# Two-layer pre-norm transformer on eight cores: 47 TensorE fillers in place of 72, and the first half of x loaded as two token tiles

## The chip, the cores and the metric

One Trainium2 chip, eight cores. Each core computes one sequence of 512 tokens with 256 features; the cores exchange nothing. The metric is the device time in microseconds of the slowest core, over one execution of the whole program. The kernel before: 185.7 us, median of three runs (185.15 to 185.71).

## What is computed

```python
x = x + L0_attn(_layernorm(x), gamma, beta, w_qkv)      # 16 heads of 16, causal softmax
x = x + L0_ffn(_layernorm(x), w_gate, w_up, w_down)     # silu(gate) * up; x, h and weights through fp4 per block of 16
x = x + L1_attn(_layernorm(x), Wq, bq, Wk, bk, Wv, bv, Wo, bo)   # causal, window of 64
x = x + L1_ffn(_layernorm(x), w_gate, w_up, w_down)     # integer weights / 127
```

## The kernel before

The 512 tokens of a core are two halves of 256, each of two token tiles of 128. An attention half is called i = 0 to 3 (0 and 1 in the first layer, 2 and 3 in the second), an MLP half i = 1 to 4. Products in fp32 are made of three passes over a high and a low part of each operand (`PASSES`), so a tile is written as `xT_h` and `xT_l`.

The order of the work is a table written out by hand, `ORDERS`: for each engine a list of steps such as `tp.0.1` (half 0, token tile 1), which that engine goes through in this order. A function for each engine turns a step into instructions, with a wait on a semaphore for everything the step needs. A step can thus start only when those before it on its engine have been issued, and when its own waits are over.

`warm.N@B` in PE's list is no step: `read_orders` hangs it on the step behind it, and `keep_warm` (L776 to L783) issues N matmuls of a bf16 identity, 128x512, into bank B, whose result nobody reads. They are the fillers. They wait for nothing but the last reader of bank B, and the first ones for the constants of POOL.

The steps of the opening, by engine:
- SP: `xload.0` (both tiles of the first half of x in one transfer, L616), `wload.0` (first piece of the MLP weights; waits for `x_loaded0`, L648), `xload.1`, `wload.1`, then the copies of q and k into rows.
- ACT loads `affine` and the two chunks of w_qkv, rounds them into the high part (`w0.0`, `w0.1`, L1038), and writes constants into the rows tiles in between.
- DVE: two memsets of the rows tiles (`kpad`, L1284), then for tile 0 and tile 1 the statistics (`st`, L1243), their aggregate (`ag`, L1248) and the variance (`ln.0.t.0`, L1221); then the normalised tiles (`ln.0.t.1`, L1225) with `w0.0` (low part of the weights, L1234) between them; then `tp.0.0` and `tp.0.1` (scaling by gamma and beta, L1293), `w0.1`, and the low parts of xT (L1299). After these come the statistics of the second half (`st.1.1`) and the fp4 steps of the first weight piece (`wq.0.*`, L574 to L594).
- POOL: `ln.0.0.0` and `ln.0.1.0` (the power of -1/2, L710), `masks.2` (seven selects of `band_q`, L658), `qpad.0.1` (memset, L692), `ln.1.1.0`, `wq.0.3` (L586, L587), `ln.1.0.0`, `masks.3` (six selects of `band_k`), `wq.0.7` (L597).
- PE: fillers, `tp.0.0` (two transposes of normalised tile 0, L801), fillers, `tp.0.1`, fillers, `qk.0.0`, `v.0`, `qk.0.1` (twelve matmuls each, L817 and L832), fillers and `tp.1.1`, `tp.1.0`, fillers, `max.0.0.0` (first scores, L850), and further on `wt.0.0` (transposes of the first weight piece, L981), which waits for `wq.0.7`.

The wait of DVE's `st` on the load of x is at L1240; `increments` and `RAISES` name what a step raises, from which the waited values are counted.

Of the kernel before, what the change touches and what calls it, by code (L numbers as in the profile page):

```python
# [34 lines left out]
P = 128  # L35
# [84 lines left out]
def width(step):  # L120
# [8 lines left out]

ORDERS = {  # L130
    "PE": """
warm.32@0 tp.0.0@4 warm.7@0 tp.0.1@1 warm.9@0 qk.0.0@0 v.0@4 qk.0.1@2 warm.2@3 tp.1.1@7 warm.1@3 tp.1.0@4 warm.6@3
max.0.0.0@1 max.0.0.1@5 max.0.1.0@2 max.0.1.1@0 wt.0.0@3 wt.0.1@7 negmax.0.0@6 max.0.2.0@5 max.0.2.1@2 negmax.0.1@4
qk.1.0@1 max.0.3.0@4 negmax.0.2@0 qk.1.1@5 exp.0.0.0@6 exp.0.0.1@2 max.0.3.1@0 wt.1.0@3 exp.0.1.0@6 max.1.0.0@3
max.1.0.1@1 pv.0.0.0@5 pv.0.0.1 wt.1.1@6 exp.0.2.0@3 exp.0.1.1@7 max.1.0.2@5 max.1.0.3@0 out.0.0@4 pv.0.1.0@3 pv.0.1.1
negmax.0.3@7 exp.0.2.1@6 wt.2.0@5 out.0.1@3 negmax.1.0@2 wt.2.1@7 max.1.1.0@0 max.1.1.1@5 pv.0.2.0@2 pv.0.2.1
max.1.1.2@3 exp.0.3.0@0 out.0.2@5 exp.0.3.1@2 max.1.1.3@3 max.1.2.0@6 v.1@1 pv.0.3.0@2 pv.0.3.1 wt.3.0@3 max.1.2.1@6
negmax.1.1@5 exp.1.0.0@0 out.0.3@4 max.1.2.2@2 exp.1.0.2@6 exp.1.0.1@4 max.1.2.3@0 wt.3.1@3 exp.1.0.3@2 max.1.3.0@6
# [150 lines left out]
def increments(step):  # L289

    kind, i = step[0], step[1]
    par = step[2] % 2 if kind == "negmax" else 0
    if kind == "pv":
        return {"pv_done": 1, "oT_ready": 1} if step[3] == key_tiles(i)[-1] else {"pv_done": 1}
    if kind == "out":
        return {"oT_tok": 1, "o_ready": 1, **({"x_att": 1} if att(i)[0] == 0 else {})}
    if kind == "dc":
        return {"dc_done": 1, **({"x_ffn": T} if step[2] == IC1 - 1 else {})}
    if kind == "dn":
        return {"dn_ps": 1, **({"x_ffn": 1} if step[2] % 2 else {})}  # L300
    if kind == "qk":
        return {"qk_ps": 1, "qk_hi": 1, "qk_ready": 1}
    return {
        "xload": {f"x_loaded{i % 2}": 16},
        "w0": {"w0_hi": 1, "w0_lo": 1},
        "st": {"stats": 1},
        "ag": {"mean": 1},
        "ln": ({"moments": 1, "rstd": 1}, {"xh_ready": 1})[step[3] if kind == "ln" else 0],
        "stF": {"statsF": 1},
        "agF": {"meanF": 1},  # L310
        "lnF": ({"momentsF": 1, "rstdF": 1}, {"xhF_ready": 1})[step[3] if kind == "lnF" else 0],
        "rcp": {"sums_in": 1},
# [12 lines left out]
        "wo": {"wo_ps": 1, "x_wo": 1},
        "xq": ({"qx_max": 1}, {"qx_floor": 1}, {"qx1": 1}, {"qx2": 1}, {"qx_unit": 1}, {"qx_sum": 1}, {"qx3": 1},
               {"xq_ready": 1})[step[3] if kind == "xq" else 0],
        "tpF": {"xTF_ps": 1, "xTF_hi": 1, "xTF_ready": 1},
        "u": {"gu_ps": 1, "tanh_ready": 1, "h_ready": 1, **({} if kind == "u" and whole_silu(step) else {"act_ready": 1})},
        "hq": ({"qh_max": 1}, {"qh_floor": 1}, {"qh1": 1}, {"qh2": 1}, {"qh_unit": 1}, {"qh_sum": 1}, {"qh3": 1},  # L330
               {"hq_ready": 1})[step[3] if kind == "hq" else 0],
        "hT": {"hT_ps": 1, "hT_hi": 1, "hT_ready": 1},
        "c": {"gu_ps": 1, "tanh_ready": 1, "g_ready": 1},
        "h1": {"h1_hi": 1, "h1_ready": 1},
        "wload": {f"w_first{i}" if i < 2 else f"w_loaded{i % 2}": 16},
        "wq": ({"wq_max": 1}, {"wq_floor": 1}, {"wq1": 1}, {"wq2": 1}, {"wq_unit": 1}, {"wq_sum": 1}, {"wq3": 1},
# [61 lines left out]
def two_layers(nc, d, out):  # L398
# [13 lines left out]
    def at(name, step, k=None):  # L412

        return sems[name], pr.after(name, step, k)

    ctx = ExitStack()
    with ctx:
# [46 lines left out]
        qk = [sb(f"qk{c}", [P, 4, HS], F32R) for c in range(2)]  # L464
# [24 lines left out]
        xres = [tokens("xres0"), tokens("xres1")]  # L489
# [56 lines left out]
        sems = {n: signal(n) for n in names}  # L546
# [63 lines left out]
        def _(sp):  # L610

            begun = set()
            for step in pr.orders["SP"]:
                kind, i = step[0], step[1]
                if kind == "xload":
                    sp.dma_start(xres[i], d["x"][i * HS:(i + 1) * HS, :].rearrange("(t p) e -> p t e", p=P))\  # L616
                      .then_inc(sems[f"x_loaded{i}"], 16)
                elif kind == "rows":
# [17 lines left out]
                elif kind == "negmax":  # L636
                    g = step[2]
                    sp.wait_ge(*at("nm_round", step))
                    sp.dma_start(q_rows[att(i)[1]][g // 2][KX - 1:KX, heads_of(g), :].bitcast(F32), nm[g % 2][:, :].bitcast(F32))\
                      .then_inc(sems[f"nm_in{g % 2}"], 16)  # L640
                elif kind == "store":
                    s = ffn(i)[1]
                    for t in range(T):
                        sp.wait_ge(*at("x_ffn", ("dc", i, IC1 - 1), t + 1))
                        sp.dma_start(out[(s * T + t) * P:(s * T + t + 1) * P, :], xres[s][:, t, :]).then_inc(sems["stored"], 16)
                elif kind == "wload":
                    if i == 0:
# [563 lines left out]
        def _(dve):  # L1211
# [15 lines left out]
            for step in pr.orders["DVE"]:  # L1227
                kind, i = step[0], step[1]
# [285 lines left out]
```

## Time and profile before

| | |
|---|---|
| median of three runs | 185.7 us (185.15, 185.70, 185.71) |
| the profiled execution | 184.62 us |
| its span on the slowest core (core 1) | 182.8 us; all cores 180.7 to 182.8 |
| busy | PE 94%, DVE 79%, ACT 61%, POOL 52% |
| fillers (L781) | 72 matmuls, 19.2 us busy |

A span is the time from a core's first instruction to its last; the execution's time has about 1.8 us more around it. A timeline row gives start and duration of one or several merged instructions, engine, line, what is written from what, the count, and in brackets how long the engine stood before it and what released it. PEld is the loading of weights into TensorE, which goes beside its matmuls.

### The profile page before, as it was taken

The numbers are of one execution on the slowest core, as the hardware profiler recorded it, in microseconds if no ns is written. First come the engines' busy times: TensorE is split into PE (matmuls) and PEld (weight loads), VectorE is DVE, ScalarE is ACT, GpSimd is POOL, SyncE is SP. The second block draws the span as 40 slices with busy tenths as digits, with TensorE's granted clock in tenths as the row PEclk, the third lists the DMA queues.
The fourth block names the chain that finished last, engine by engine and source line by source line (L and its number), as shares of the span: only waits on it lengthen the run. The fifth ranks groups of instructions, "written<-read, shape, count | busy, mean of one in ns | idle before, by whom it ended". The sixth has DMA issues, their size and how long they took to land.

```text
span 182.8 us, 4291 instructions; the slowest of 8 cores (180.7 to 182.8 us)
## 1 busy us (share of the span) xinstructions
PE 172.6 (94%) x1502; PEld 143.2 (78%) x1502; DVE 143.9 (79%) x326; ACT 110.8 (61%) x213; POOL 95.1 (52%) x136
## 2 busy tenths in 40 slices
PE   5998989999999999999799899899999999999993
PEld 1356669977777669878399798899898989899992
DVE  6819997999999987858989999898175585289783
ACT  5725927796797698796267354146635535654860
POOL 6681878557699858989998865235000011002000
PEclk9999999999999999999999999999999999999998
DMA  5830475557702000620000105705554000000011
GB/s 99 236 125 0 130 198 109 135 137 208 240 5 80 4 0 1 242 106 4 4 0 17 41 0 143 204 4 123 134 155 116 3 4 1 5 0 4 0 57 57
DMA packets 11860, 14.30 MB, mean 78 GB/s; under 512 B 1280, under 2 KB 10688, under 8 KB 11840
## 3 DMA queue, kind: packets, MB, share of 16 engines
q1 hardware_dynamic: 8960, 8.20, 16.2%
q10 hardware_dynamic: 1824, 3.48, 7.4%
q0 software_dynamic: 1056, 2.36, 4.1%
q8 instruction: 12, 0.20, 0.5%
q14 instruction: 8, 0.07, 0.1%
HBM read 7.15 MB, written 0.52 MB: 42 GB/s over the span
## 4 chain that ended last, share of the span: by engine, by line
PE 75%; POOL 8%; DVE 8%; issue 3%; DMA 2%; ACT 1%; SPq 0%; DVEq 0%; POOLq 0%; ACTq 0%
PE ps L923 9%; PE ps L1015 6%; PE ps L889 6%; PE ps L781 6%; PE ps L850 5%; PE ps L970 4%; PE ps L817 4%; PE ps L898 4%; PE ps L858 4%; PE ps L853 3%; PE ps L894 3%; PE ps L1028 3%; PE ps L981 2%; DMA rows<-qk 2%; PE ps L903 2%
## 5 line engine op out<-in xcount | busy, mean ns | idle before, releaser
L1335 DVE TENSOR_REDUCE negm<-ps 128x4 f32<-128x768 f32 (+4 forms) x40 | 39.3, 1000 | 6.0 <-PE ps L858 4.2
L1108 ACT ACTIVATE work<-ps 128x1024 f32<-128x1024 f32 (+3 forms) x40 | 32.3, 831 | 10.7 <-PE ps L898 6.7
L710 POOL TENSOR_TENSOR ln_rs<-ln_ve,neg_half 128x1 f32<-128x1 f32 x16 | 10.0, 626 | 50.1 <-DVE ln_ve L1221 49.7
L597 POOL TENSOR_TENSOR work<-work,q_neg 128x768 f32<-128x768 f32 (+4 forms) x18 | 17.8, 992 | 12.5 <-DVE work L594 11.4
L781 PE MATMUL ps<-identb 128*128 128x512 bf16 x72 | 19.2, 420 | 2.2 <-POOLq L665 2.2
L1038 ACT ACTIVATE work<-ps 128x256 f32<-128x256 f32 (+3 forms) x34 | 14.3, 434 | 10.7 <-PE ps L923 5.8
L587 POOL TENSOR_TENSOR work<-work,q_maxima 128x768 f32<-128x768 f32 (+4 forms) x18 | 17.8, 991 | 0.0
L923 PE MATMUL ps<-work 128*32 128x256 f32 (+3 forms) x352 | 17.0, 321 | 0.0
L781 PEld LDWEIGHTS ps<-identb 128*128 128x128 bf16 x72 | 7.5, 107 | 11.1 <-issue 3.3
L850 PE MATMUL ps<-rows 127*128 127x128 f32 (+3 forms) x64 | 15.9, 359 | 0.3 <-POOLq L690 0.3
L889 PE MATMUL ps<-rows 128*128 128x256 f32 (+1 forms) x96 | 15.9, 292 | 0.0
L591 DVE SCALAR_TENSOR_TENSOR work<-work 128x768 f32<-128x768 f32 (+4 forms) x18 | 13.1, 730 | 2.3 <-ACT work L1172 1.2
L898 PE MATMUL ps<-rows 128*128 128x192 f32 (+2 forms) x80 | 14.1, 302 | 0.0
L858 PE MATMUL ps<-rows 127*128 127x128 f32 (+1 forms) x64 | 13.6, 331 | 0.0
L594 DVE SCALAR_TENSOR_TENSOR work<-work 128x768 f32<-128x768 f32 (+4 forms) x18 | 13.3, 748 | 0.1
L889 PEld LDWEIGHTS ps<-rows 128*128 128x128 f32 x96 | 12.7, 190 | 0.8 <-issue 0.6
L898 PEld LDWEIGHTS ps<-rows 128*128 128x128 f32 x80 | 12.7, 194 | 0.0
L923 PEld LDWEIGHTS ps<-work 128*32 128x32 f32 x352 | 8.9, 109 | 4.6 <-issue 0.7
L1015 PE MATMUL ps<-xTF_h,w_first 128*128 128x256 f32 x48 | 12.0, 286 | 0.1
L858 PEld LDWEIGHTS ps<-rows 127*128 127x128 f32 x64 | 11.6, 195 | 0.1
L1015 PE MATMUL ps<-xTF_l,w_first 128*128 128x256 f32 x48 | 11.7, 279 | 0.0
L853 PE MATMUL ps<-band_q,identb 128*128 128x384 bf16 x32 | 10.7, 335 | 0.8 <-DMA rows<-qk 0.7
(153 smaller groups left out, 492.5 us busy)
## 6 DMA issues: line engine op xcount, KB each, us to landing
rows<-qk SPq DMA_DIRECT2D x48, 128.0 KB, 2.7
w_first<-in_w_gu POOLq DMA_DIRECT2D x1, 1536.0 KB, 9.2
work<-in_w_att ACTq DMA_DIRECT2D x2, 512.0 KB, 4.9
work<-in_w_qkv ACTq DMA_DIRECT2D x2, 384.0 KB, 6.1
work<-in_w_gu SPq DMA_DIRECT2D x2, 384.0 KB, 6.2
w_gu_h<-in_w_dn POOLq DMA_DIRECT2D x1, 768.0 KB, 6.1
work<-in_w_dn ACTq DMA_DIRECT2D x2, 352.0 KB, 4.4
work<-in_x SPq DMA_DIRECT2D x2, 256.0 KB, 4.6
```

The lines of the kernel that those rows point to most:

```text
L587: return eng.tensor_tensor(block_pairs(xn), block_pairs(xn), q_max[w][:, 0:n // 2, :].unsqueeze(3).to_broadcast([P, n // 2, 2, BLK]), ALU. ...
L597: return eng.tensor_tensor(blocks(dst), blocks(xn), per_block(q_neg[w], xn.shape[-1] // BLK), ALU.mult)
L781: pe.matmul(ps[:, bank, :], identb[:, :], repeated(identb, 4), start=True, stop=True, skip_group_check=True)
L850: pe.matmul(cols[:, m, :], q[0:KX - 1, j, q0:q0 + P], keys[0:KX - 1, j, 0:n], start=(m % per_bank == 0), stop=False, skip_group_check=True)
L853: pe.matmul(cols[:, m, :], identb[:, :], band_q[:, half:half + 2, :], start=True, stop=False, skip_group_check=True)
L858: last = pe.matmul(cols[:, m, (t + 1) * SPAN - (hi - lo):(t + 1) * SPAN], q[0:KX - 1, j, t * P:(t + 1) * P], keys[0:KX - 1, j, lo:hi], sta ...
L889: last = pe.matmul(cols[:, m, :], keys[:, j, tile * P:(tile + 1) * P], q[:, j, lo:HS], start=(m % per_bank == 0), stop=(final and not diag ...
L898: last = pe.matmul(cols[:, m, o0:o0 + hi - lo], keys[:, j, kt * P:(kt + 1) * P], q[:, j, lo:hi], start=False, stop=(kt == key_tiles(i)[-1] ...
L923: last = pe.matmul(ps[32 * j:32 * j + 32, s, lo:hi], v_pad[:, kt, GH * g + j, :], p, start=first, stop=final, skip_group_check=True)
L1015: last = pe.matmul(by_chunk(s)[:, which, :], w_gu1[:, c, which * I1 + c1 * P:which * I1 + (c1 + 1) * P], xTF[xp][:, c, :], start=(n == 0), ...
L1108: act.activation(dst, head_columns(s, n, heads)[:, :, skip:n], ACT.Exp, scale=HD ** -0.5)\
L1335: dve.tensor_reduce(dst, src, AX_X, ALU.max, negate=True).then_inc(sems["max_done"], 1)
```

## The change

Three of the numbers of fillers ahead of the first projection fall, and those around `tp.1.1`, `tp.1.0` and `max.0.0.0` are placed anew: 32, 7, 9, 2, 1, 6 become 11, 5, 8, 3, 0, 5. The 15 ahead of `tpF.2.0` stay. The first half of x comes in two transfers of one token tile each; tile 0 raises `x_loaded0`, tile 1 the new `x_late0`, for which `st.0.1` and `wload.0` now wait.

```diff
 ORDERS = {
     "PE": """
-warm.32@0 tp.0.0@4 warm.7@0 tp.0.1@1 warm.9@0 qk.0.0@0 v.0@4 qk.0.1@2 warm.2@3 tp.1.1@7 warm.1@3 tp.1.0@4 warm.6@3
-max.0.0.0@1 max.0.0.1@5 max.0.1.0@2 max.0.1.1@0 wt.0.0@3 wt.0.1@7 negmax.0.0@6 max.0.2.0@5 max.0.2.1@2 negmax.0.1@4
...
+warm.11@0 tp.0.0@4 warm.5@0 tp.0.1@1 warm.8@0 qk.0.0@0 v.0@4 qk.0.1@2 warm.3@3 tp.1.1@7 tp.1.0@4 warm.5@3 max.0.0.0@1
+max.0.0.1@5 max.0.1.0@2 max.0.1.1@0 wt.0.0@3 wt.0.1@7 negmax.0.0@6 max.0.2.0@5 max.0.2.1@2 negmax.0.1@4 qk.1.0@1
...
-        "xload": {f"x_loaded{i % 2}": 16},
+        "xload": {f"x_loaded{i % 2}": 16, **({} if i else {"x_late0": 16})},
...
-    "SP": ["x_loaded0", "x_loaded1", "rows_in0", "rows_in1", "rows_in2", "rows_in3", "nm_in0", "nm_in1", "stored", "w_first0", "w_first1"],
+    "SP": ["x_loaded0", "x_late0", "x_loaded1", "rows_in0", "rows_in1", "rows_in2", "rows_in3", "nm_in0", "nm_in1", "stored", "w_first0", "w_first1"],
...
-                if kind == "xload":
+                if kind == "xload" and i == 0:
+                    for t, name in enumerate(("x_loaded0", "x_late0")):
+                        sp.dma_start(xres[0][:, t, :], d["x"][t * P:(t + 1) * P, :]).then_inc(sems[name], 16)
+                elif kind == "xload":
                     sp.dma_start(xres[i], d["x"][i * HS:(i + 1) * HS, :].rearrange("(t p) e -> p t e", p=P))\
                       .then_inc(sems[f"x_loaded{i}"], 16)
...
                     if i == 0:
-                        sp.wait_ge(*at("x_loaded0", ("xload", 0)))
+                        sp.wait_ge(*at("x_late0", ("xload", 0)))
...
                     if a == 0:
-                        dve.wait_ge(*at(f"x_loaded{i}", ("xload", i)))
+                        dve.wait_ge(*at("x_late0" if (i, t) == (0, 1) else f"x_loaded{i}", ("xload", i)))
```

PE's instructions at the start of the program, before (L781 are the fillers, L801 the transposes of the first half's tiles, L817 the first matmul of qk.0.0):

```order
L781 MATMUL ps<-identb 128x512 x32
L801 MATMUL ps<-ident,work 128x128 x2
L781 MATMUL ps<-identb 128x512 x7
L801 MATMUL ps<-ident,work 128x128 x2
L781 MATMUL ps<-identb 128x512 x9
L817 MATMUL ps<-xT_h,w_first 128x256
```

and of the change (its lines are three further down):

```order
L784 MATMUL ps<-identb 128x512 x11
L804 MATMUL ps<-ident,work 128x128 x2
L784 MATMUL ps<-identb 128x512 x5
L804 MATMUL ps<-ident,work 128x128 x2
L784 MATMUL ps<-identb 128x512 x8
L820 MATMUL ps<-xT_h,w_first 128x256
```

The same steps in the same order, with 24 fillers ahead of the first projection in place of 48.

PE's instructions between qk.0.1 and the first scores, before:

```order
L817 MATMUL ps<-xT_h,w_first 128x256
L781 MATMUL ps<-identb 128x512 x2
L801 MATMUL ps<-ident,work 128x128 x2
L781 MATMUL ps<-identb 128x512
L801 MATMUL ps<-ident,work 128x128 x2
L781 MATMUL ps<-identb 128x512 x6
L850 MATMUL ps<-rows 128x128 x4
```

and of the change:

```order
L820 MATMUL ps<-xT_h,w_first 128x256
L784 MATMUL ps<-identb 128x512 x3
L804 MATMUL ps<-ident,work 128x128 x4
L784 MATMUL ps<-identb 128x512 x5
L853 MATMUL ps<-rows 128x128 x4
```

The transposes of the second half's two tiles now follow each other, and nine fillers have become eight.

SP's transfers at the start of the program, before (in_x is x, in_w_gu the MLP weights):

```order
L616 DMA work<-in_x 128x2x256
L607 DMA work<-in_w_gu 128x3x256
L616 DMA work<-in_x 128x2x256
L607 DMA work<-in_w_gu 128x3x256
L633 DMA rows<-qk 16x8x256 x12
```

and of the change:

```order
L617 DMA work<-in_x 128x256 x2
L607 DMA work<-in_w_gu 128x3x256
L619 DMA work<-in_x 128x2x256
L607 DMA work<-in_w_gu 128x3x256
L636 DMA rows<-qk 16x8x256 x12
```

One issue more stands ahead of the first weight load. The lists of DVE, ACT and POOL are the same in both.

## Rows read from the trace of the kernel before

**Rows 1.** The page, chain that ended last, by engine, core 1
```profile
PE 75%; POOL 8%; DVE 8%; issue 3%; DMA 2%; ACT 1%; SPq 0%; DVEq 0%; POOLq 0%; ACTq 0%
```

**Rows 2.** Timeline of core 1 (start us, us, engine, line, what)
```profile
2.20 9.53 PE L781 MATMUL ps<-identb 128*128 128x512 bf16 x32 [2.20 <-POOLq L665]
...
5.48 0.37 DVE L1243 BATCH_NORM_STATS2 ln_st<-work 128x6 f32<-128x256 f32 x1
...
6.25 0.43 DVE L1243 BATCH_NORM_STATS2 ln_st<-work 128x6 f32<-128x256 f32 x1
...
7.08 0.41 DVE L1225 TENSOR_SCALAR work<-work,ln_mv,ln_rs 128x256 f32<-128x256 f32 x1
...
8.32 0.41 DVE L1225 TENSOR_SCALAR work<-work,ln_mv,ln_rs 128x256 f32<-128x256 f32 x1
...
9.12 0.83 ACT L1038 ACTIVATE w_first<-work 128x768 fp32r<-128x768 f32 x1
...
13.30 0.38 PE L801 MATMUL ps<-ident,work 128*128 128x128 f32 x2
...
13.80 0.73 DVE L1293 TENSOR_SCALAR work<-ps,affine 128x128 f32<-128x128 f32 x2 [1.00 <-PE ps L801]
14.44 0.95 DVE L1234 TENSOR_TENSOR w_first<-work,w_first 128x768 fp32r<-128x768 f32 x1
...
15.31 0.75 DVE L1299 TENSOR_TENSOR xT_l<-work,xT_h 128x256 fp32r<-128x256 f32 x2
```

**Rows 3.** The chain in order of time, core 1 (start us, us, what)
```profile
16.16 1.66 PE ps L817 x12
```

**Rows 4.** Timeline of core 1, weight loads of the first 32 fillers
```profile
6.45 0.15 PEld L781 LDWEIGHTS ps<-identb 128*128 128x128 bf16 x1 [0.28 <-issue]
...
6.87 0.15 PEld L781 LDWEIGHTS ps<-identb 128*128 128x128 bf16 x1 [0.27 <-issue]
...
7.26 3.98 PEld L781 LDWEIGHTS ps<-identb 128*128 128x128 bf16 x19 [0.23 <-issue]
```

**Rows 5.** Timelines, the first 32 fillers of core 0, then of core 4
```profile
2.21 8.41 PE L781 MATMUL ps<-identb 128*128 128x512 bf16 x32 [2.21 <-POOLq L665]
2.21 9.88 PE L781 MATMUL ps<-identb 128*128 128x512 bf16 x32 [2.21 <-POOLq L665]
```

**Rows 6.** Spans and mean granted clock of cores
```profile
core 1: 182.8 us, clock 0.996
core 2: 182.3 us, clock 1.000
```

**Rows 7.** Timeline of core 1, POOL
```profile
8.58 3.28 POOL L658 TENSOR_SCALAR_AFFINE_SELECT band_q<-band_q 128x192 bf16<-128x192 bf16 x7 [0.15 <-POOL band_q L676]
...
12.03 1.80 POOL L692 MEMSET rows<- 128x2048 f32 x1 [0.17 <-POOL band_q L658]
...
17.90 0.55 POOL L710 TENSOR_TENSOR ln_rs<-ln_ve,neg_half 128x1 f32<-128x1 f32 x1 [4.06 <-DVE ln_ve L1221]
```

**Rows 8.** Timeline of core 2, POOL
```profile
17.23 0.55 POOL L710 TENSOR_TENSOR ln_rs<-ln_ve,neg_half 128x1 f32<-128x1 f32 x1 [3.38 <-DVE ln_ve L1221]
```

**Rows 9.** Timeline of core 1, first transposes of weights
```profile
27.33 0.87 PE L981 MATMUL ps<-ident,work 128*128 128x128 f32 x6 [0.43 <-POOL work L597]
```

**Rows 10.** Timeline of core 1, SP's first weight load
```profile
3.97 0.39 SPq L607 DMA_DIRECT2D work<-in_w_gu  x1
```

**Rows 11.** The page, DMA issues (count, KB each, us to landing)
```profile
work<-in_w_gu SPq DMA_DIRECT2D x2, 384.0 KB, 6.2
```

**Rows 12.** Timeline of core 1, short windows, DVE and POOL side by side
```profile
21.86 1.01 DVE L591 SCALAR_TENSOR_TENSOR work<-work 128x768 f32<-128x768 f32 x1
22.20 0.87 POOL L658 TENSOR_SCALAR_AFFINE_SELECT band_k<-band_k 128x192 bf16<-128x192 bf16 x1
...
23.70 1.08 POOL L658 TENSOR_SCALAR_AFFINE_SELECT band_k<-band_k 128x128 bf16<-128x128 bf16 x1
23.75 0.89 DVE L594 SCALAR_TENSOR_TENSOR work<-work 128x768 f32<-128x768 f32 x1
```

More of the change, by code:

```diff
@@ L131 @@
     "PE": """
-warm.32@0 tp.0.0@4 warm.7@0 tp.0.1@1 warm.9@0 qk.0.0@0 v.0@4 qk.0.1@2 warm.2@3 tp.1.1@7 warm.1@3 tp.1.0@4 warm.6@3
-max.0.0.0@1 max.0.0.1@5 max.0.1.0@2 max.0.1.1@0 wt.0.0@3 wt.0.1@7 negmax.0.0@6 max.0.2.0@5 max.0.2.1@2 negmax.0.1@4
-qk.1.0@1 max.0.3.0@4 negmax.0.2@0 qk.1.1@5 exp.0.0.0@6 exp.0.0.1@2 max.0.3.1@0 wt.1.0@3 exp.0.1.0@6 max.1.0.0@3
-max.1.0.1@1 pv.0.0.0@5 pv.0.0.1 wt.1.1@6 exp.0.2.0@3 exp.0.1.1@7 max.1.0.2@5 max.1.0.3@0 out.0.0@4 pv.0.1.0@3 pv.0.1.1
+warm.11@0 tp.0.0@4 warm.5@0 tp.0.1@1 warm.8@0 qk.0.0@0 v.0@4 qk.0.1@2 warm.3@3 tp.1.1@7 tp.1.0@4 warm.5@3 max.0.0.0@1
+max.0.0.1@5 max.0.1.0@2 max.0.1.1@0 wt.0.0@3 wt.0.1@7 negmax.0.0@6 max.0.2.0@5 max.0.2.1@2 negmax.0.1@4 qk.1.0@1
+max.0.3.0@4 negmax.0.2@0 qk.1.1@5 exp.0.0.0@6 exp.0.0.1@2 max.0.3.1@0 wt.1.0@3 exp.0.1.0@6 max.1.0.0@3 max.1.0.1@1
+pv.0.0.0@5 pv.0.0.1 wt.1.1@6 exp.0.2.0@3 exp.0.1.1@7 max.1.0.2@5 max.1.0.3@0 out.0.0@4 pv.0.1.0@3 pv.0.1.1
 negmax.0.3@7 exp.0.2.1@6 wt.2.0@5 out.0.1@3 negmax.1.0@2 wt.2.1@7 max.1.1.0@0 max.1.1.1@5 pv.0.2.0@2 pv.0.2.1
```

## The prediction, made before the change was run

> **What bounds the kernel now.** I read the chain that ended last first: 75% of it lies on PE, 8% each on POOL and DVE [rows 1], so time is won only where PE stands or does work that nobody needs. The change touches the opening, up to about 24 us, so next comes the timeline of the slowest core there. PE issues 32 fillers from 2.20 us and they last 9.53 us, to 11.73 [rows 2]. The normalised tile 0 of x, for which the transposes tp.0.0 wait, is written by 7.08 + 0.41 = 7.49 us, and tile 1 by 8.32 + 0.41 = 8.73 [rows 2]. So for 4 us the first transpose stands behind fillers on its own engine. Behind it come seven more fillers, tp.0.1 at 13.30, the scaling by gamma and beta on DVE at 13.80, the low half of w_qkv at 14.44, the low halves of xT at 15.31 [rows 2], and qk.0.0, twelve matmuls from 16.16 that last 1.66 [rows 3].
>
> Why the fillers last that long: their weight loads come 0.42 us apart (6.45 and 6.87), then 19 of them in 3.98 us, 0.21 each [rows 4]. 512 columns in 0.42 us is the 1.2 GHz level of TensorE's clock, in 0.21 the 2.4 GHz level. On core 1 the rate doubles about 5 us after PE's first matmul. Elsewhere it doubles at other times: the same 32 fillers last 8.41 us on core 0 and 9.88 on core 4 [rows 5], that is some 7 slow ones and 14 ((9.88 - 32 x 0.213) / 0.214), up to 5.4 and 8.3 us. The fillers' end is thus on the path of every core, and their number is too high on all of them.
>
> POOL is the second engine to watch. On core 1 it makes seven selects of the band mask from 8.58, zeroes half of the rows tile from 12.03 to 13.83, and then stands 4.06 us until 17.90, when DVE hands over the variance of the second half of x [rows 7]; on core 2 that is at 17.23 [rows 8]. From there it works nearly without a gap to the first scaled weight piece, and PE waits for that (0.43 us) before it transposes it at 27.33 [rows 9]. POOL's chain from 17.90 leads to the end, as PE's does.
>
> **The change, part by part.**
> *21 fillers fewer ahead of tp.0.0 (11 in place of 32).* At 0.42 us each, 11 end at 2.20 + 11 x 0.427 = 6.9 us, even where the clock has not risen. tp.0.0 then waits for its data, not for fillers: about 7.55. DVE takes its result when ln.0.1.1 is done, 8.73.
> *2 fewer ahead of tp.0.1 (5 in place of 7).* 7.55 + 0.22 for the two transposes + 5 x 0.21 = 8.8, just when tile 1 is there. DVE's second scaling starts 0.5 us after the transposes (13.30 to 13.80) [rows 2], or when its first is over: 8.75 + 0.64 = 9.4. From there I take the old distances: 0.64 to the low half of w_qkv (10.0; its high half is ready on ACT at 9.12 + 0.83 = 9.95, 0.1 us earlier), 0.87 to the low halves of xT (10.9), 0.85 to qk.0.0: 11.8, against 16.16. That is 4.4 us.
> *1 fewer ahead of qk.0.0 (8 in place of 9).* Issued from 9.0 they end at 10.7, before 11.8: hidden, worth nothing.
> *Ahead of tp.1.1, tp.1.0 and max.0.0.0: 3, 0, 5 in place of 2, 1, 6.* One filler less, 0.21 us, shortly before PE waits for POOL [rows 9]; bound 0 to 0.21, I take 0.
> *x's first half in two transfers.* DVE's first statistics start at 5.48, right behind its memset of the rows tile, while SP, which waits for the whole half before its first weight load, issues that at 3.97 [rows 10]. An earlier tile 0 therefore meets a busy DVE: 0. The second issue puts tile 1, and SP's wload.0, xload.1 and wload.1 behind it, one issue later, 0.4 us [rows 10]. Tile 1 is read at 6.25 [rows 2], so it has about 1.9 us in hand. wload.0 would land at about 4.4 + 6.2 = 10.6 [rows 11] and is now read at about 11.9: 1.3 us in hand where it was over 5. Cost 0; should it be late, at most the 0.4.
> *What comes in front of what.* DVE and POOL keep their orders, but DVE's work moves 4.4 us earlier beneath POOL's selects. With the variance 2.59 us behind the low halves of xT (15.31 to 17.90) [rows 2, 7], POOL could be asked at 13.5. It is free at 13.83 at best, so POOL, not PE, sets the gain from here.
> And POOL's selects are slower beside some DVE work. A select of 192 columns took 0.87 us while DVE ran L591, one of 128 columns 1.08 beside L594; each ended 0.15 to 0.2 after DVE's [rows 12], while the seven on an idle DVE run in steps of (12.03 - 8.58) / 7 = 0.49 [rows 7]. The Trainium skill says the same of such pairs ("SBUF — State Buffer", Who interferes with whom): a DVE instruction with two inputs in SBUF blocks a GpSimd one that reads SBUF, for as long as it runs. By that rule, the trace agrees, L1234 and L1299 block too. In the new order L1234 runs from 10.0 to 11.0 and the two L1299 to 11.65, over POOL's fourth select (10.05) and the fifth. The fourth ends at about 11.2, the fifth at 11.85, two more follow at 12.0 and 12.5, the memset at 13.0 in place of 12.03: POOL is free at 14.9. Bounds: 13.9 (no blocking) and 15.6 (both blocks whole, 1.7 us). I take 14.9, since L591 and L594 have the same form, two inputs in SBUF and 768 columns, as L1234.
>
> **The sum.** Core 1 gains 17.90 - 14.9 = 3.0 us, core 2 17.23 - 14.9 = 2.3. Core 1 ends at 179.8, core 2 at 182.3 - 2.3 = 180.0 [rows 6]. The slowest core loses 2.8 to 2.9 of 182.8. The profiled execution took 184.62 us, so the sum says 181.7. The median of the runs, 185.7, lies 1.1 above that execution. Part of this is the moment at which the clock rises, which now leaves the path, so I carry over half: **182.2 us**.
>
> **The rivals.**
> *POOL isn't blocked.* Then it is free at 13.9 and core 2, again the last, gains 3.3 and ends at 179.0: 3.8 us less than 182.8, 180.8 by the profiled execution and 181.3 with the same half. For it: L1234 is another operation than L591 and L594. Against it: [rows 12]. 20%.
> *The clock rises late.* PE now stands from 6.9 to 7.5 and again before qk.0.0. On cores 1 and 4 the rate doubled only at 7.3 and 8.3 us, when or after the fillers now have a hole. If it stays at 0.42 a filler, tp.0.1 comes at 10.1, its eight fillers end at 13.9 and qk.0.0 starts there: 2.2 us gained, 185.7 - 2.2 = 183.5. Core 0, fast at 5.4, would not notice; one late core is enough. The Trainium skill ("TensorE: Matmul & The Clock Gate", What's actually happening) has the slow clock as the resting state that activity lifts, a rule that speaks against removing fillers. 15%.
> *Slower: the clock stays at 1.2 GHz through the projections.* qk.0.0, v.0 and qk.0.1 are 36 matmuls at 1.66 / 12, about 0.13 each; at half the rate each costs some 0.12 more, 4.3 in all, against the 2.2 of the earlier start. It decides from 2.2 / 0.12 = 19 matmuls on; with all 36 it gives 185.7 + 2.1 = 187.8. Against it: 24 fillers and 4 transposes still lie ahead of qk.0.0, and the latest core shown reached the fast rate after 14 fillers [rows 5]. 6%.
> *The change doesn't do what it says.* The gain meets a transfer (w_gu, the second half of x) that lands late, or a later wait that was hidden takes it back: 185.7. Against it: both have over a microsecond in hand by the numbers above, and nothing later than POOL's memset has a time of its own; every later wait is for work that moves along. 4%.
> The rest, 55%, is my forecast, 181.7 (nothing of the 1.1 carried) to 182.8 (all of it).
>
> **How the numbers follow.** About 0.3% (0.55 us) is what a measurement can tell from no change. Forecast and the first two rivals are faster: 0.55 + 0.20 + 0.15 = 0.90; same 0.04; slower 0.06. The range goes from the first rival less the carried half, about 180.9, to the second plus 0.5, 184.0; left out are the last two rivals and the tails.
>
> **What would show it.** In the profile after: a filler block of 11 that ends by 7; tp.0.0 at 7.5, idle for DVE; first qk matmul near 11.8; POOL's selects 10 to 12 us with one over 0.8 us; POOL's idle of 4 us gone and ln_rs at 14.9; all cores within about 1 us at the point where they were 1.5 apart. Wrong if qk.0.0 starts after 13.5 with fillers still 0.42 apart there (clock), if ln_rs comes at 13.9 (no blocking), or if the opening shrinks by 3 us and the span does not.

## The result

The changed kernel took 182.28, 182.62 and 182.98 us in three of its six runs, and 181.90 us in one more run on record, against a median of 185.23 for the kernel before. The three other runs (198.3 to 198.5), in which two cores had a mean granted clock of 0.85, are left out here, and so is every such run below. Over the four runs that count the ratio is 0.9845, with a 95% interval of 0.9814 to 0.9877; carried to 185.23 that is 182.4 us. Run again later beside other variants, the same kernel gave 0.9878 (0.9828 to 0.9928). The profiled execution took 182.28 us, with spans of 178.5 to 180.5.

Its cores, from the list of spans (compare [rows 6]):

```profile
core 1: 179.0 us, clock 1.000
core 2: 179.7 us, clock 0.999
...
core 5: 180.5 us, clock 1.000
```

The chain that ended last, by engine, on the page (compare [rows 1]):

```profile
PE 74%; DVE 8%; POOL 7%; DMA 5%; issue 3%; ACT 1%; SPq 1%; DVEq 0%; POOLq 0%; ACTq 0%
```

DMA has come up from 2% to 5%. The 3% are the load of x: the chain of core 5 now begins with it, up to the statistics of tile 1, as the chain in order of time shows (start us, us, what):

```profile
1.19 5.38 DMA work<-in_x
```

The opening of core 0, timeline (compare [rows 2, 3, 7]; the row of 1.14 us is from a window of its own inside the seven selects):

```profile
2.21 4.87 PE L784 MATMUL ps<-identb 128*128 128x512 bf16 x11 [2.21 <-POOLq L668]
...
6.25 0.43 DVE L1246 BATCH_NORM_STATS2 ln_st<-work 128x6 f32<-128x256 f32 x1
...
7.55 0.44 PE L804 MATMUL ps<-ident,work 128*128 128x128 f32 x2 [0.46 <-DVE work L1228]
...
8.58 4.09 POOL L661 TENSOR_SCALAR_AFFINE_SELECT band_q<-band_q 128x192 bf16<-128x192 bf16 x7
...
8.90 0.38 PE L804 MATMUL ps<-ident,work 128*128 128x128 f32 x2
...
10.04 0.95 DVE L1237 TENSOR_TENSOR w_first<-work,w_first 128x768 fp32r<-128x768 f32 x1
10.05 1.14 POOL L661 TENSOR_SCALAR_AFFINE_SELECT band_q<-band_q 128x192 bf16<-128x192 bf16 x1
...
10.90 1.05 DVE L1302 TENSOR_TENSOR xT_l<-work,xT_h 128x256 fp32r<-128x256 f32 x2
...
12.06 0.35 PE L820 MATMUL ps<-xT_h,w_first 128*128 128x256 f32 x1 [1.05 <-DVE xT_l L1302]
...
12.84 1.81 POOL L695 MEMSET rows<- 128x2048 f32 x1 [0.17 <-POOL band_q L661]
...
14.61 0.55 POOL L713 TENSOR_TENSOR ln_rs<-ln_ve,neg_half 128x1 f32<-128x1 f32 x1
```

The filler block ends at 7.08, before tile 0 is normalised, and tp.0.0 now waits for DVE. POOL's idle of 4 us is gone: ln_rs follows the memset directly. One select started beside DVE's L1237 and lasted 1.14 us; the quiet ones take 0.35 each and start every 0.49, so the seven took 4.09 us in place of 3.28. DVE paid as well: its pair L1302, beside the next selects, took 1.05 us in place of 0.75, each of the two 0.56 in place of 0.42.

Seven cores look like this, with qk.0.0 at 12.06 to 12.50 and ln_rs at 14.33 to 14.61. Core 5, the slowest, does not:

```profile
6.58 0.39 SPq L607 DMA_DIRECT2D work<-in_w_gu  x1
6.66 0.43 DVE L1246 BATCH_NORM_STATS2 ln_st<-work 128x6 f32<-128x256 f32 x1 [0.34 <-DMA work<-in_x]
...
8.44 2.34 PE L784 MATMUL ps<-identb 128*128 128x512 bf16 x5
...
8.99 3.28 POOL L661 TENSOR_SCALAR_AFFINE_SELECT band_q<-band_q 128x192 bf16<-128x192 bf16 x7 [0.15 <-POOL band_q L679]
...
10.57 0.63 PE L804 MATMUL ps<-ident,work 128*128 128x128 f32 x2
...
13.85 0.35 PE L820 MATMUL ps<-xT_h,w_first 128*128 128x256 f32 x1 [0.76 <-DVE xT_l L1302]
...
15.59 0.55 POOL L713 TENSOR_TENSOR ln_rs<-ln_ve,neg_half 128x1 f32<-128x1 f32 x1 [1.34 <-DVE ln_ve L1224]
```

Here five fillers last 2.34 us, the 1.2 GHz level, until after 10 us; elsewhere they last 1.24 to 1.32. (The granted clock that the profile gives for 9 to 11 us is 1.00 on core 5 as on core 0: the level is read from the spacing of the fillers.) Tile 1 of x was waited for (0.34 us). And the seven selects take 3.28 us again, because DVE's two-input instructions came only when they were over or nearly so: core 5 is a natural control for the blocking.

Where the time went, as means over the eight cores of each profile (first start of a matmul of the stage, read to 0.1 us on each core; the last column is the mean span):

| kernel | first scores | wt.0.0 | first MLP, gate and up | second layer, band scores | span |
|---|---|---|---|---|---|
| before | 23.25 | 26.82 | 69.90 | 113.94 | 181.93 |
| changed | 19.74 | 23.86 | 67.05 | 111.11 | 179.43 |

PE's first scores come 3.5 us earlier, the first weight transposes 3.0, the end 2.5. About 0.5 is given back after wt.0.0: 0.1 before the first MLP and 0.3 behind the first band scores of the second layer, that is after 111 us. Why, no experiment settles.

### The profile page after: what moved, and what is told of

Its sections match the earlier page's. It is cut to its first block, busy times and chain, and to the rows that moved or that the text cites. A ratio compares the mean times of both kernels' runs of the same rounds, so it can differ in the third digit from the quotient of the medians.

```text
span 180.5 us, 4242 instructions; the slowest of 8 cores (178.5 to 180.5 us)
## 1 busy us (share of the span) xinstructions
PE 169.1 (94%) x1477; PEld 141.2 (78%) x1477; DVE 144.1 (80%) x326; ACT 110.7 (61%) x213; POOL 95.1 (53%) x136
## 4 chain that ended last, share of the span: by engine, by line
PE 74%; DVE 8%; POOL 7%; DMA 5%; issue 3%; ACT 1%; SPq 1%; DVEq 0%; POOLq 0%; ACTq 0%
PE ps L926 9%; PE ps L1018 6%; PE ps L892 6%; PE ps L973 6%; PE ps L853 5%; PE ps L820 4%; PE ps L901 4%; PE ps L861 4%; PE ps L856 3%; PE ps L897 3%; DMA work<-in_x 3%; PE ps L1031 3%; PE ps L984 3%; PE ps L1002 2%; DMA rows<-qk 2%
## 5 line engine op out<-in xcount | busy, mean ns | idle before, releaser
L1041 ACT ACTIVATE work<-ps 128x256 f32<-128x256 f32 (+3 forms) x34 | 14.3, 435 | 10.6 <-PE ps L926 5.7
L784 PE MATMUL ps<-identb 128*128 128x512 bf16 x47 | 14.8, 470 | 2.2 <-POOLq L668 2.2
L861 PE MATMUL ps<-rows 127*128 127x128 f32 (+1 forms) x64 | 13.7, 331 | 0.0
L784 PEld LDWEIGHTS ps<-identb 128*128 128x128 bf16 x47 | 5.3, 117 | 8.5 <-issue 3.6
```

The source lines that it names most:

```text
L784: pe.matmul(ps[:, bank, :], identb[:, :], repeated(identb, 4), start=True, stop=True, skip_group_check=True)
L861: last = pe.matmul(cols[:, m, (t + 1) * SPAN - (hi - lo):(t + 1) * SPAN], q[0:KX - 1, j, t * P:(t + 1) * P], keys[0:KX - 1, j, lo:hi], sta ...
```

## The experiments

Every kernel was timed beside the kernel before (medians 185.21, 185.18 and 185.14 in the three sessions) and profiled in one of its runs. The intervals of most ratios overlap. The mean of a run's eight spans scatters less than its slowest core in all kernels but e6 (standard deviation 0.14 to 0.44 us, against 0.23 to 1.09), and is 182.2 for the kernel before in each session. So the variants are compared by it too:

| kernel | runs | mean of the eight spans, us | ratio |
|---|---|---|---|
| changed | 4 | 179.5 | 0.9845 |
| changed, again (e12) | 4 | 179.5 | 0.9878 |
| e1, fillers alone | 6 | 179.5 | 0.983 |
| e2, split alone | 11 | 182.2 | 0.9998 |
| e3, masks moved | 6 | 180.2 | 0.9868 |
| e4, no fillers | 6 | 180.1 | 0.9864 |
| e5, band_k late | 6 | 178.9 | 0.9819 |
| e6, e3 with a wait | 6 | 179.4 | 0.9836 |
| e7, 14, 2, 8 | 6 | 179.3 | 0.9834 |
| e8, w_qkv behind x | 4 | 179.9 | 0.9858 |
| e9, e5 without split | 6 | 179.0 | 0.9849 |
| e10, e9 with 14, 2, 8 | 6 | 179.0 | 0.9829 |
| e11, e9, memset late | 10 | 179.7 | 0.9908 |

### e1: the fillers alone

The kernel before with all of the change's filler counts, x in one transfer:

```diff
-warm.32@0 tp.0.0@4 warm.7@0 tp.0.1@1 warm.9@0 qk.0.0@0
+warm.11@0 tp.0.0@4 warm.5@0 tp.0.1@1 warm.8@0 qk.0.0@0
```

> The kernel before with the change's numbers of fillers alone; x's first half in one transfer again. My theory: the whole gain comes from the fillers, and the split of x costs a little, since in the changed kernel tile 1 was there only at 4.8 to 6.6 us (the whole half at 3.6 to 4.2 before) and held back DVE on one core. So ratio to before 0.980 to 0.984, SP's first weight load at about 4 us on every core, DVE's second statistics at 6.25 on every core, POOL's ln_rs for the second half at 14.4 to 14.6, since its band_q selects are still blocked. Rival (the split gives part of the gain by an earlier start): ratio 0.988 or more.

Measured: ratio 0.983 (0.9777 to 0.9884), spans 178.7 to 180.0; first scores at 19.57, wt.0.0 at 23.66 on the mean. The fillers bring the whole gain: the mean of the spans is that of the changed kernel, 179.5. That the split costs a little, as the theory had it, is not shown. Nor does a run take the six numbers of fillers one by one; by the rows above it is the 21 fewer ahead of tp.0.0 that PE stood behind.

### e2: the split alone

The changed kernel with the 72 fillers of before:

```diff
-warm.11@0 tp.0.0@4 warm.5@0 tp.0.1@1 warm.8@0 qk.0.0@0
+warm.32@0 tp.0.0@4 warm.7@0 tp.0.1@1 warm.9@0 qk.0.0@0
```

> The kernel before with the two transfers of x alone; all 72 fillers. Theory: 1.00 (0.998 to 1.002), because tile 0 meets a busy DVE and a tile 1 that comes 1 to 2.6 us late is still covered by the fillers' 4 us; SP's weight loads move to 4.8 us and later. Rival, the split helps: 0.995 or less. Rival, the weight loads it delays are missed: 1.003 or more.

Measured: 185.28 us, ratio 0.9998 (0.9973 to 1.0023). The split is worth nothing. It is not without effect, though: SP's first weight load, which waits for tile 1, was issued at 4.37 to 6.77 us, where the whole half had landed by 3.63 to 4.19. Behind 32 fillers nobody noticed.

### e8: why tile 1 lands late

```diff
+            act.wait_ge(*at("x_loaded0", ("xload", 0)))
             for c in range(EC):
                 act.dma_start(w0_stage[:, c, :], w0_src[c]).then_inc(prep_w0[c], 16)
```

> The changed kernel with the two chunks of w_qkv issued by ACT only when tile 0 of x has landed (about 3.5 us). It asks why tile 1 lands late, 4.8 to 6.6 us in place of 3.6 to 4.2 for the whole half in one transfer. Theory A, it shares the DMA engines with the 768 KB of w_qkv that ACT issues from 1.19 us: then tile 1 lands at 3.6 to 4.2 here on all cores, and SP issues wload.0 then. Rival B, a second transfer on the same queue is late by itself, as each of its packets is half as long: SP issues wload.0 at 4.8 or later still. The cost: w_qkv lands at about 8 us, its high halves are ready at 8.9 and 9.8 or later, qk.0.0 comes 0 to 1.5 us later; ratio 0.983 to 0.993.

SP and ACT queues of core 0 in e8:

```profile
0.73 0.87 SPq L617 DMA_DIRECT2D work<-in_x  x2
...
2.96 0.82 ACTq L1046 DMA_DIRECT2D work<-in_w_qkv  x2
3.30 0.39 SPq L607 DMA_DIRECT2D work<-in_w_gu  x1
```

With w_qkv out of the way, wload.0 goes out at 3.27 to 3.37 on six cores; 4.10 and 5.10 on cores 7 and 2, earlier than most of the changed kernel's 4.79 to 6.58 but not explained. Tile 1 was read at 6.25 on all eight. So the second transfer is not slow by itself: most of its delay comes with the 768 KB of w_qkv, issued from 1.19 us on the other queue, that are under way at the same time. Why a whole half beside the same 768 KB lands by 3.6 to 4.2 no run shows. The time, 0.9858 (0.9812 to 0.9904), is that of the changed kernel: what tile 1 wins, w_qkv loses (qk.0.0 at 12.35 to 13.36).

The same kernel run again (e12) shows what the split can cost:

> The changed kernel once more, unaltered, beside the variants. Theory: ratio 0.982 to 0.987, tile 1 of x late again on most cores (SP's first weight load at 4.7 to 6.6), ln_rs of the second half at 14.3 to 14.6 where the clock is up by 8 us. What it can tell: whether one late core (5 in the first profile) belongs to this kernel. Theory A, chance by core and execution: late on none to two cores, and if so on others than core 5. Rival B, core 5 is late each time.

Timeline of core 6, its slowest core, at 180.1 us:

```profile
7.37 0.39 SPq L607 DMA_DIRECT2D work<-in_w_gu  x1
7.44 0.43 DVE L1246 BATCH_NORM_STATS2 ln_st<-work 128x6 f32<-128x256 f32 x1 [1.12 <-DMA work<-in_x]
...
15.81 0.55 POOL L713 TENSOR_TENSOR ln_rs<-ln_ve,neg_half 128x1 f32<-128x1 f32 x1
```

Tile 1 was 1.2 us late for DVE, and ln_rs came at 15.81, on the other cores at 14.41 to 14.94. This time no core had a late clock, and core 5 was an ordinary one (178.8): theory A. In the eight profiles with the split and w_qkv beside it (64 cores), DVE began the second statistics after 6.5 us on eight cores, up to 7.44; in the five without the split, that of before among them, at 6.25 or 6.26 on all forty. The times cannot separate e1 (0.983) from the changed kernel (0.9845, 0.9878): their intervals overlap, and the means of the spans agree to 0.1 us.

### e4: no fillers ahead of the scores

```diff
-warm.11@0 tp.0.0@4 warm.5@0 tp.0.1@1 warm.8@0 qk.0.0@0 v.0@4 qk.0.1@2 warm.3@3 tp.1.1@7 tp.1.0@4 warm.5@3 max.0.0.0@1
+tp.0.0@4 tp.0.1@1 qk.0.0@0 v.0@4 qk.0.1@2 tp.1.1@7 tp.1.0@4 max.0.0.0@1
```

> The changed kernel without any of the 32 fillers ahead of the first scores (the 15 further on stay). It prices TensorE's clock. By the clock rival the 36 projection matmuls run at half the rate, 0.24 us apart instead of 0.12: 4.3 us for all of them, ratio 0.995 to 1.005. If the clock rises while they run, about half of that, 0.990 to 0.995. If fillers buy nothing, the ratio is the changed kernel's 0.984.

PE on core 4 in e4:

```profile
8.74 0.69 PE L804 MATMUL ps<-ident,work 128*128 128x128 f32 x2 [0.44 <-DVE work L1228]
12.26 0.55 PE L820 MATMUL ps<-xT_h,w_first 128*128 128x256 f32 x1 [2.84 <-DVE xT_l L1302]
...
14.96 0.63 PE L835 MATMUL ps<-w_first,xT_h 128*128 128x256 f32 x2
...
17.95 0.47 PE L820 MATMUL ps<-xT_h,w_first 128*128 128x256 f32 x2
18.25 0.28 PE L820 MATMUL ps<-xT_l,w_first 128*128 128x256 f32 x1
```

qk.0.0 takes 14.96 - 12.26 = 2.70 us in place of 1.5, and the rate doubles only at 18.2 (on core 1 at 16.4). That is the clock of the prediction's slower rival, for half to three quarters of the 36 projection matmuls: from first start to last they take 6.0 to 6.8 us over the cores, where the changed kernel takes 4.1 to 4.2. Yet the kernel takes 182.86 us, ratio 0.9864 (0.982 to 0.9908), below the 0.990 to 0.995 expected for a clock that rises meanwhile: scores come 1.1 us later than in the changed kernel, the mean span is 0.6 longer (180.1 against 179.5 over the runs). The old fillers cost the wait behind them; all that the new ones still buy is about 0.6.

### e7: 14, 2, 8 in place of 11, 5, 8

```diff
-warm.11@0 tp.0.0@4 warm.5@0 tp.0.1@1 warm.8@0 qk.0.0@0
+warm.14@0 tp.0.0@4 warm.2@0 tp.0.1@1 warm.8@0 qk.0.0@0
```

> The changed kernel with its fillers ahead of the first projection dealt 14, 2, 8 in place of 11, 5, 8. The first block then ends at 8.1 to 8.2 on cores whose clock is still at 1.2 GHz, and PE has no hole of 0.5 us between 7.0 and 7.55. Theory A, the hole is what made the clock rise late on one core of the changed kernel's profile: all cores reach 0.21 us per filler by the third block and qk.0.0 is at 12.0 to 12.5 on all; ratio 0.981 to 0.985. Rival B, the late core comes whatever the hole: one or more cores still show 0.42 us per filler after 9 us and qk.0.0 at 13 or later in some profile; ratio equal to the changed kernel's. Slower side C: where the clock rises late anyway the 14 delay the first transposes by 0.6 us but DVE takes their result only at 8.7, so nothing is lost.

Ratio 0.9834 (0.9802 to 0.9867), no late core, qk.0.0 at 11.95 to 12.58. The rate had doubled inside the first block on every core, by 7.8 us at the latest, so the case in question, a slow clock at the end of the block, did not arise. This does not show that the hole at 7 us made core 5 late. In the eleven profiles with 24 fillers ahead of qk.0.0, that core is the only one of 88 whose fillers still ran 0.42 us apart after 9 us, and cores with a longer hole were fast behind it: PE of core 6 in e12 stood 1.65 us before tp.0.0, and its five fillers lasted 1.24. A single late core is rare whatever the hole; its cause stays open.

### e3 and e6: is it the selects that hold back ln_rs?

e3 moves masks.2 (`band_q`) from in front of the memset to where masks.3 stood, and masks.3 to behind hq.2.3.7, where POOL stands idle for 5.7 us on core 1 of the changed kernel:

```diff
-... ln.0.1.0 masks.2 qpad.0.1 ln.1.1.0 wq.0.3 ln.1.0.0 masks.3 wq.0.7
+... ln.0.1.0 qpad.0.1 ln.1.1.0 wq.0.3 ln.1.0.0 masks.2 wq.0.7
-... hq.2.3.7 ln.3.0.0
+... hq.2.3.7 masks.3 ln.3.0.0
```

> The changed kernel with POOL's band_q selects (masks.2) moved to where the band_k selects stood, and those (masks.3) to behind POOL's last scaling of the first layer, at about 113 us, where POOL stands 6 us. Theory (POOL's blocked selects set the gain): ln_rs of the second half is no longer at 14.6 but waits for DVE's variance, at 13.2 to 13.6, and the spans fall by 1 to 1.3 us more, ratio 0.977 to 0.980. Rival (PE's and DVE's own chain sets it, POOL was only late beside it): ln_rs comes at 13.3 and the spans stay within 0.3 us of the changed kernel's. Second rival (exp.2.0.0 now waits for the moved masks): up to 2 us slower.

The theory fell, and the first rival with it: ln_rs stayed at 14.52 (14.80 on core 0), ratio 0.9868 (0.9821 to 0.9915), and the mean of the spans is 0.7 longer than the changed kernel's. The second rival fell too: the moved selects were done at 115.6 to 116.7, over 3 us before PE read their mask. Timeline of core 1 in e3:

```profile
7.87 1.80 POOL L695 MEMSET rows<- 128x2048 f32 x1
8.29 1.52 DVE L1228 TENSOR_SCALAR work<-work,ln_mv,ln_rs 128x256 f32<-128x256 f32 x1
...
9.87 0.44 PE L804 MATMUL ps<-ident,work 128*128 128x128 f32 x2 [0.80 <-DVE work L1228]
...
14.52 0.55 POOL L713 TENSOR_TENSOR ln_rs<-ln_ve,neg_half 128x1 f32<-128x1 f32 x1 [4.85 <-DVE ln_ve L1224]
```

The memset now lay over DVE's normalising of tile 1, which takes 0.41 us elsewhere. It took 1.52 and ended 0.14 after the memset. e6 adds one wait:

```diff
                 elif kind == "qpad":
+                    if step[2] == 1:
+                        pool.wait_ge(*at("xh_ready", ("ln", 0, 1, 1)))
                     pool.memset(q_rows[i][step[2]][:, :, :].bitcast(F32), 0.0).then_inc(sems["q_padded0"], 1)
```

> The kernel with the masks moved (e3) with one wait more: POOL zeroes the rows tile only when DVE has normalised tile 1, so that memset no longer runs over it. Theory A: in e3 that memset made the normalising of tile 1 1.52 us long in place of 0.41 and moved everything on DVE behind it; with the wait it is 0.41 again, tp.0.1 comes at 8.9 to 9.2 (e3 9.87), qk.0.0 at 12.0 to 12.3 (12.79), and the variance of the second half, now set by DVE alone, at 13.6 to 13.9 (14.52). Rival B, the memset was not the cause (tile 1 landed late, or the clock): tp.0.1 stays at 9.8 and qk.0.0 at 12.8. For the whole time: masks.2 with its 4.6 us stands ahead of the first scaled weight piece, so wt.0.0 gains only part of it: 23.8 to 24.2 on the mean (e3 24.6, changed kernel 23.86), ratio 0.983 to 0.986.

Timeline of core 0 in e6:

```profile
8.29 0.41 DVE L1230 TENSOR_SCALAR work<-work,ln_mv,ln_rs 128x256 f32<-128x256 f32 x1
...
8.76 1.81 POOL L697 MEMSET rows<- 128x2048 f32 x1 [0.84 <-DVE work L1230]
...
10.05 0.95 DVE L1239 TENSOR_TENSOR w_first<-work,w_first 128x768 fp32r<-128x768 f32 x1
...
10.92 0.76 DVE L1304 TENSOR_TENSOR xT_l<-work,xT_h 128x256 fp32r<-128x256 f32 x2
...
13.51 0.55 POOL L715 TENSOR_TENSOR ln_rs<-ln_ve,neg_half 128x1 f32<-128x1 f32 x1 [2.94 <-DVE ln_ve L1226]
```

Theory A holds. Tile 1 takes 0.41 us, the pair L1304 is back at 0.76, and ln_rs is at 13.51 on cores 0, 2 and 6, where x and w_qkv are on time, and at 13.81 to 14.46 on the others: on the first three 1.1 us before the changed kernel's 14.6, and DVE sets it on all. So it was POOL's queue that held ln_rs back in the changed kernel. The time is 182.11 us, 0.9836 (0.9803 to 0.9869): masks.2 now stands ahead of the first scaled weight piece, and wt.0.0 comes at 24.01 on the mean.

### e5, e9, e10, e11: what is late next

e5 leaves masks.2 alone and only moves masks.3 (`band_k`) behind hq.2.3.7:

```diff
-... masks.2 qpad.0.1 ln.1.1.0 wq.0.3 ln.1.0.0 masks.3 wq.0.7
+... masks.2 qpad.0.1 ln.1.1.0 wq.0.3 ln.1.0.0 wq.0.7
-... hq.2.3.7 ln.3.0.0
+... hq.2.3.7 masks.3 ln.3.0.0
```

> The changed kernel with one step of POOL moved: masks.3 (band_k, six selects, 4.3 us) from ahead of the first scaled weight piece (wq.0.7) to behind hq.2.3.7, where POOL stands idle. Theory A, POOL's queue sets the time from the second half's variance to the first weight transposes: in the changed kernel the piece starts at 22.29 on core 1 although its DVE input is ready at 21.16, so without masks.3 it starts at 21.2 to 21.4, wt.0.0 comes 0.9 to 1.1 us earlier (mean over the cores 22.9 in place of 23.86) and the span loses 0.5 to 1.0: ratio to the kernel before 0.979 to 0.982. Rival B, PE's own work ends last there: wt.0.0 comes earlier by under 0.3 us or PE fills the time with an equal wait behind it, ratio as the changed kernel, 0.983 to 0.986. ln_rs of the second half stays at 14.4 to 14.6 in both.

Ratio 0.9819 (0.978 to 0.9858), 181.7 us in the median of the runs that count; wt.0.0 at 23.2 on the mean, 0.7 earlier than in the changed kernel, 22.5 at best. The interval of the ratio holds both A and B. The 0.7 us and the mean of the spans, 178.9 against 179.5, speak for A, though short of the 0.9 to 1.1 us that it named. e9 is e5 without the split:

> The change's fillers, x's first half whole again, and masks.3 (band_k) behind hq.2.3.7. In the kernel with the split and masks.3 late (e5) the late tile 1 held back cores 1 and 6 (statistics at 7.05, weights at 7.53) and the first weight transposes came at 22.5 to 23.8. Theory A, the split costs once POOL's queue is shorter: here the statistics of tile 1 are at 6.25 on all cores, wt.0.0 at 22.5 to 22.8 on most and at 23.0 or less on the mean (e5 23.2), ratio 0.976 to 0.981, at or below e5's 0.982. Rival B, the spread of e5 comes from w_qkv, not from tile 1: mean of wt.0.0 at 23.2 again, same ratio as e5 within 0.002.

Theory A is not borne out. The second statistics do begin at 6.26 on all cores, but wt.0.0 came at 23.54 on the mean, later than e5's, and the ratio was 0.9849 (0.9807 to 0.9891). The profile is of the slowest of six runs (183.63, the others 181.23 to 182.66), that of e5 of one of its fastest (181.16); over all runs the means of the spans are 179.0 and 178.9. So the split costs nothing that these runs can tell, with a short POOL queue either. What now ends last is in the waits. In the changed kernel PE waited for POOL just ahead of wt.0.0 on five cores (core 1) and on the others for SP's copies of q and k into rows (core 2):

```profile
23.84 0.87 PE L984 MATMUL ps<-ident,work 128*128 128x128 f32 x6 [0.36 <-POOL work L597]
...
22.30 0.63 PE L853 MATMUL ps<-rows 127*128 127x128 f32 x4 [1.14 <-DMA rows<-qk]
```

In e9, on core 4, POOL is done at 22.46 and the copies are not:

```profile
20.96 1.50 POOL L597 TENSOR_TENSOR work<-work,q_neg 128x768 f32<-128x768 f32 x1 [3.35 <-DVE work L594]
...
23.07 0.63 PE L850 MATMUL ps<-rows 127*128 127x128 f32 x4 [1.65 <-DMA rows<-qk]
...
24.82 1.49 PE L981 MATMUL ps<-ident,work 128*128 128x128 f32 x6
```

Core 2 of e9, where no copy was waited for, had wt.0.0 at 22.48. In the 24 cores of e5, e9 and e10 PE never waits for POOL there; on 20 of them it waits for a copy, 0.20 to 1.65 us; why the copies land at other times from core to core stays open. The rival's reading, w_qkv, is no better: on core 4 qk.0.0 was early, at 12.17.

e10 is e9 with 14, 2, 8 fillers:

> As e9, with the fillers dealt 14, 2, 8 in place of 11, 5, 8. In e7 that put tp.0.1 at 8.74 in place of 8.90 on cores whose data is early, and qk.0.0 at 11.95 in place of 12.06. Theory A: the same 0.1 us earlier here, so a ratio equal to e9's or 0.001 below, and no core with fillers 0.42 us apart after 9 us. Rival B, the clock rises late on some core in spite of the three more: qk.0.0 at 13 or later there, ratio not below e9's.

181.58 us, 0.9829 (0.979 to 0.9868); wt.0.0 at 23.26, no late core, as A said, with the copies waited for on all eight cores. e11 is e9 with the memset behind ln.1.0.0:

```diff
-... masks.2 qpad.0.1 ln.1.1.0 wq.0.3 ln.1.0.0 wq.0.7
+... masks.2 ln.1.1.0 wq.0.3 ln.1.0.0 qpad.0.1 wq.0.7
+                    if step[2] == 1:
+                        pool.wait_ge(*at("xh_ready", ("ln", 1, 0, 1)))
```

> As e9, with POOL's memset qpad.0.1 (1.81 us) moved from ahead of ln.1.1.0 to behind ln.1.0.0, where it waits until DVE has normalised the second half's tile 0. Theory A: ln_rs of the second half is set by DVE alone, at 14.0 to 14.2 in place of 14.3 to 14.6, and wt.0.0 comes 0.3 to 0.5 us before e9's; ratio 0.974 to 0.979. Rival B, the rows tile is zeroed at 19 to 20 us in place of 14.6, SP's copies of heads 8 to 15 (rows.0.2, rows.0.3), and whatever is queued behind them on SP, go out 2 to 3 us later, and PE waits for the scores of these groups or for the negated maxima: ln_rs and wt.0.0 as in A, but the time gained is given back before the first MLP, ratio as e9's or above, up to 0.985.

Rival B, in PE's waits on core 2 of e11:

```profile
22.89 0.82 PE L983 MATMUL ps<-ident,work 128*128 128x128 f32 x6
...
25.29 0.64 PE L852 MATMUL ps<-rows 127*128 127x128 f32 x4 [1.37 <-DMA rows<-qk]
```

ln_rs at 13.80 to 14.21 and wt.0.0 at 23.02 as promised, and then the scores of later heads wait for rows that were zeroed at 18 to 20 us. By the first MLP only 0.2 us of the 0.9 gained on the changed kernel at wt.0.0 is left (66.8 against 67.0 on the mean). The time is 183.16 us, ratio 0.9908 (0.9881 to 0.9936), above the 0.985 that rival B allowed, and the mean of the spans 0.7 longer than e9's. The profile is of its fastest run, 182.01, so what the slower ones lose besides is not seen. In the traces, POOL time freed this way was taken back through SP's queue.

## Why the prediction came out as it did

- **Fillers, PE.** Block of 11 to 6.9, tp.0.0 at 7.55: measured 7.08 at the latest, and 7.55 on six cores (7.63 and 7.96 where tile 1 was waited for). e1 and e2 put the whole gain there.
- **qk.0.0 at 11.8, by the old distances:** 12.06 to 12.50. Two distances had changed. The pair of low halves took 1.05 us, not 0.75, because a select had started first; the prediction let DVE block POOL but never POOL DVE. And where w_qkv landed late, the low half of the weights held up tile 1 behind it in DVE's order, as on core 1:

```profile
7.92 0.96 DVE L1237 TENSOR_TENSOR w_first<-work,w_first 128x768 fp32r<-128x768 f32 x1 [0.43 <-ACT w_first L1041]
...
8.80 0.43 DVE L1228 TENSOR_SCALAR work<-work,ln_mv,ln_rs 128x256 f32<-128x256 f32 x1
```

- **POOL sets the gain, ln_rs at 14.9:** right in mechanism. On core 0 the fourth select ends at 10.05 + 1.14 = 11.19 (predicted 11.2), on other cores it is the fifth that is held. But only one was: the fifth of core 0, which the pair of low halves was to block until 11.85, ran from 11.34 in its usual 0.35, and the pair was the one that waited. So the memset starts at 12.6 to 12.8, not 13.0, and ln_rs comes at 14.3 to 14.6. The margin is thin: on core 1 DVE's variance was ready 0.4 us before the memset ended. e6 shows what lies beneath, 13.5.
- **Rival, POOL isn't blocked:** refuted by the traces. One select takes 0.87 to 1.15 us beside L1237 on seven cores and none on core 5, whose L1237 comes behind them.
- **The split costs nothing, one issue, at most 0.4 us:** the step that failed. By SP's first weight load, tile 1 lands 1.0 us (core 0) to 2.7 us (core 5) later than the whole half did, not 0.4, since it is under way together with w_qkv (e8). That mostly left something of the 1.9 us in hand; on one core in eight it did not, and on core 5 here and core 6 in e12 it was in the slowest core. wload.0, with 1.3 us in hand by the prediction, was not waited for by DVE in any profile.
- **Rival, clock late:** it happened, on one core of eight, and that core was the slowest, 180.5 us. There qk.0.0 came at 13.85 (13.9 in the rival). Tile 1 was 0.4 us late there too, but on core 1 of e5, where it was 0.8 late and the clock was up, qk.0.0 came at 12.86: the greater part is the clock's. The price was smaller, ln_rs 1.0 us behind its neighbours' and a span 0.8 above the next core's: the neighbours' ln_rs stood behind POOL until 14.3 to 14.6, with DVE's variance ready at 13.7 to 14.2, while on core 5 POOL stood 1.34 us for DVE.
- **Rival, slower:** e4 produced its clock for half to three quarters of the 36 matmuls, which took 1.8 to 2.7 us longer, and still the first scores came only 1.1 later: its price of 4.3 was wrong. The twelve of qk.0.0 took 1.2 us longer, 0.10 each and not 0.12. Of the 36 matmuls only those of qk.0.0 lead to the first copies; v.0 and qk.0.1 run beside SP's transfers.
- **The sum.** Core 1 was to gain 3.0 at ln_rs, core 2 2.3; they gained 3.34 and 2.84, and 3.8 and 2.6 at the end. The slowest core was to lose 2.8 to 2.9 and lost 2.3, because it is another core, with a late clock and a late tile. By the profiled executions 181.7 was forecast and 182.28 came, 184.62 being before: 0.6 too low. Of the 1.1 us by which the median lay above the profiled execution, 0.55 were carried; here the four runs lie 0.2 above it in the median. The two misses go against each other, and that they leave 182.2 against 182.4 is luck, not insight. Which core is slowest in one execution is chance too: over the runs the slowest span averages 183.3 to 183.5 before and 180.7 to 180.9 in the changed kernel.

## What to carry to other kernels

Count fillers against the moment at which the data behind them is ready, at the slow rate: here 11 ended before tile 0 was ready, with 32 and the rest of the old ones the mean span was 2.5 us longer, and with none ahead of the scores 0.6 longer. When an opening shrinks, lay out again which instructions of DVE and POOL now overlap, in both directions, and which queue is late next; here a shorter POOL queue met SP's copies. Moving one step off it gained 0.5 to 0.6 us of the mean span (e5, e9, e10), moving another as well gave that back (e11). The split of x, whose first part nobody waited for, gained nothing (e2, 0.9998), and its second part came late beside the other queue's traffic: look who waits for that one. And compare variants by all their runs: a profile shows one of them, which can be the slowest (e9) or the fastest (e11).

## What the chip showed unexpectedly

A write-only memset on POOL stopped a DVE instruction with one tensor input in SBUF: 0.41 us became 1.52 in e3 (tp.0.1 came at 9.87 or later on all eight cores), and 0.41 again when the memset waited (e6). DVE's two-input subtraction L1239 ran beside the same memset (10.05 to 10.57 in e6) at its usual 0.95. The Trainium skill ("SBUF — State Buffer", Who interferes with whom) divides them so: `tensor_scalar` can enter a two-port mode that takes the pair shared with GpSimd, whoever issues first holding it for a whole instruction, while a two-input DVE instruction contends only with GpSimd's reads. By that rule, the traces agree: in these two cases, and in the pair L1302, two-input instructions that took longer beside selects, which read SBUF.

TensorE's clock rose without fillers too, but only while the projections' own matmuls ran, at 16.4 us (core 1) and 18.2 (core 4) in e4, where with 24 fillers it was up within the second block of them at the latest on 87 of 88 cores.
